# A top-2 expert layer on Trainium2: slot activations mixed ahead of one down projection

## The chip, the cores and the metric

The kernel runs on the 8 cores of one Trainium2 chip. Each core takes one of the 8 sequences (512 tokens of width 128) with a full copy of the weights; the cores exchange nothing. The metric is the device time of the slowest core in microseconds (us).

## The reference

Causal attention with 16 query heads and one key and value head, then a feed-forward layer with a shared gated network and 8 low-rank experts, of which each token takes its two best. The part that the change touches:

```python
probs = softmax(x @ gate_w.T)
vals, idx = top_k(probs, 2)
rw = vals / sum(vals, -1)                       # the two shares, they add up to 1
weight = zeros((N, E)).at[arange(N)[:, None], idx].add(rw)
common_w1 = x @ w_gate.T
common_w3 = x @ w_up.T
d1 = einsum('enr,efr->enf', einsum('nd,erd->enr', x, A1), B1) * SCALE
d3 = einsum('enr,efr->enf', einsum('nd,erd->enr', x, A3), B3) * SCALE
act = silu(common_w1[None] + d1) * (common_w3[None] + d3)
out = einsum('ne,enf->nf', weight, act) @ w_down.T
z = einsum('enf,erf->enr', act, A2)
out = out + einsum('ne,enr,edr->nd', weight, z, B2) * SCALE
```

D is 128, F is 512 (four chunks of 128), the rank R is 16, so 8 experts have 128 rank rows together. N is 512 tokens per core. All is in fp32.

## The kernel before

The 512 tokens are two halves of 256 (`a` = 0, 1; `HS` = 256), each of two tiles of 128 tokens. Attention runs in 8 rounds, four for each half; its end and the whole feed-forward layer lie after 84 us of the profile. Each engine has its program written out by hand as a sequence of calls, and they meet only in semaphores; so an instruction that waits holds up all that stands behind it on its engine.

For a half, the feed-forward layer has the tokens in columns. Eight units (`UNITS`, slot k = 0 or 1 by chunk c = 0 to 3, first all chunks of slot 0) each make the activations of one chunk for the expert that stands in this slot for each token. In order: `common(a, c)` multiplies by w_gate and w_up into PSUM; `rank_inputs(a)` makes z, the products with A1 and A3 of all experts; the routing on DVE (`first_slot`, `first_best`, `other_experts`, `second_slot`, `widen_masks`) makes masks by token, `turn_masks(a)` (PE) and `copy_masks(a)` (ACT) turn them. `mask_inputs(a)` exists twice: on DVE it multiplies z by the mask of slot 0 (four instructions, line 611), on POOL by the step from slot 0 to slot 1 (four, line 363). `update(a, t)` on PE adds the expert's part of unit t to gate and up, `gate(a, t)` on ACT takes silu, `hide(a, t)` on DVE (line 619) multiplies by up, out of PSUM. The result lies in one of four buffers `hidden[u % 4]`. `hide_high` (ACT, line 864) and `hide_rest` (DVE, line 629) cut it into a rounded part and a rest, since a matmul operand in fp32r holds fewer bits; `product` (lines 1099 to 1101) is then three matmuls, high by high, high by rest and rest by high.

Per chunk and half, `to_ranks(a, c)` makes the products with A2 and `to_outputs(a, c)` those with w_down, both for the two slots together, 512 columns wide, into one PSUM bank each (`rank_acc`, `y_acc`). At the end of a half DVE masks the ranks (`mask_ranks`, line 636), ACT copies `y_acc` out (`copy_outputs`, line 869), and `turn_back(a)` on PE multiplies the ranks by b_down (line 1188) and adds y turned by a multiplication with the identity (line 1193), for each token tile and slot. `add_outputs(a)` on DVE (lines 645 and 648) adds both slots to x, each times its share by token; SyncE stores each tile of 128 tokens when it is done (line 265).

`second_mask` (POOL, line 354) makes the mask of slot 1. POOL also cuts the weights in two during attention (`split_weights`, lines 331 and 333), w_down too, and makes the roots of the norms (`roots`, line 289), for which DVE's `refine_roots` (lines 410 and 412) and `normalise` (lines 418 to 423) wait. Line 497 (`row_max`) is an attention instruction on DVE with one input in PSUM.

## Time and profile before

| | us |
|---|---|
| median of 3 runs | 144.88 |
| all three | 144.88, 144.92, 143.38 |
| the profiled execution | 144.77 |
| its span, slowest core (core 7) | 143.0 |
| its spans, all cores | 139.8 to 143.0 |
| busy: PE, DVE, ACT, POOL | 130.9, 100.8, 91.7, 40.5 |

The profile was taken on the slowest core of one execution. Its span runs from the first to the last instruction; the execution's own time is 1.8 us longer. All stretches below are in us from the start of the span. PE is TensorE, PEld its weight loads, DVE VectorE, ACT ScalarE, POOL GpSimd, SP SyncE. A full-precision fp32 matmul (of w_raw weights or tokens, not cut in two) is two records in the trace; a transpose is one. Durations of instructions on DVE and ACT contain a start and an end that overlap with the next one: the distance from start to start tells what one costs in a row.

### The profile page before, as it was taken

Reading aid. Unit: us, or ns where it says so; the run is one execution under the profiler, and the core shown is the slowest. Engines: PE = TensorE matmul, PEld = TensorE weight load, DVE = VectorE, ACT = ScalarE, POOL = GpSimd, SP = SyncE. Lnnn points to the kernel's source line nnn. Section 1 sums busy time; section 2 is a strip of 40 time slices with the busy share of each in tenths; the row PEclk is TensorE's granted clock in tenths of the full one; section 3 lists DMA queues with packets and bytes.
Section 4 is the critical chain, followed back from the end, with each engine's and each line's share of the span. In section 5 each row is a group of like instructions: output and inputs, shape, how many; then the busy total and the mean of one; then the engine's idle time right before and its main releaser. Section 6 shows DMA issues by size and latency. Waiting matters only on the chain.

```text
span 143.0 us, 2842 instructions; the slowest of 8 cores (139.8 to 143.0 us)
## 1 busy us (share of the span) xinstructions
PE 130.9 (92%) x932; PEld 111.2 (78%) x932; DVE 100.8 (71%) x356; ACT 91.7 (64%) x246; POOL 40.5 (28%) x65
## 2 busy tenths in 40 slices
PE   6889568899999989999999999999999999799991
PEld 6668457689797967977796788679699998699881
DVE  0854779698878977957995568757646997569513
ACT  2111899797979789988689688689514751069010
POOL 4302750606044170170149500006502002900000
PEclk9999999999999999999999999999999999999999
DMA  4889300000000000000000000000000000000101
GB/s 106 185 255 287 132 2 5 0 2 0 0 5 0 0 2 5 0 0 0 2 7 0 0 0 0 5 2 0 0 5 0 0 0 5 0 0 0 39 0 39
DMA packets 4735, 3.89 MB, mean 27 GB/s; under 512 B 496, under 2 KB 3824, under 8 KB 4720
## 3 DMA queue, kind: packets, MB, share of 16 engines
q1 hardware_dynamic: 4032, 3.31, 8.1%
q10 hardware_dynamic: 688, 0.39, 1.2%
q8 instruction: 7, 0.11, 0.3%
q14 instruction: 8, 0.07, 0.2%
HBM read 3.44 MB, written 0.26 MB: 26 GB/s over the span
## 4 chain that ended last, share of the span: by engine, by line
PE 76%; DVE 9%; ACT 8%; issue 2%; DMA 2%; POOL 1%; DVEq 0%; ACTq 0%
PE psum L1058 14%; PE psum L1020 11%; PE psum L1099 7%; PE psum L1006 7%; PE psum L1101 6%; PE psum L1100 6%; PE psum L954 5%; PE psum L1008 5%; PE psum L1068 4%; ACT probs L803 3%; DMA x<-in_x 2%; PE psum L987 2%; PE psum L1041 2%; ACT probs_T L812 2%; PE psum L962 2%
## 5 line engine op out<-in xcount | busy, mean ns | idle before, releaser
L803 ACT ACTIVATE probs<-probs,neg_max 128x128 f32<-128x128 f32 (+3 forms) x64 | 35.3, 554 | 6.7 <-DVE neg_max L497 6.6
L497 DVE CUSTOM_DVE_ANT_0 probs<-psum,mask 128x128 f32<-128x128 f32 (+3 forms) x64 | 28.8, 487 | 12.6 <-PE psum L1008 12.1
L1006 PE MATMUL psum<-k_hi,q_split 128*128 128x256 f32 (+2 forms) x64 | 22.8, 368 | 2.7 <-DVE q_split L448 1.5
L812 ACT ACTIVATE probs_T<-psum 128x256 f32<-128x256 f32 (+3 forms) x32 | 22.3, 697 | 4.3 <-PE psum L1020 4.1
L1020 PE MATMUL psum<-ident,probs 128*128 128x128 f32 x160 | 22.8, 273 | 0.7 <-ACT probs_T L812 0.6
L1058 PE MATMUL psum<-probs_T,v 128*64 128x256 f32 (+1 forms) x192 | 20.8, 352 | 0.0
L1020 PEld LDWEIGHTS psum<-ident,probs 128*128 128x128 f32 x160 | 18.5, 140 | 2.7 <-issue 1.4
L1008 PE MATMUL psum<-k_lo,q_split 128*128 128x256 f32 (+2 forms) x64 | 19.9, 323 | 0.0
L1058 PEld LDWEIGHTS psum<-probs_T,v 128*64 128x64 f32 x192 | 12.4, 136 | 7.3 <-issue 2.2
L1006 PEld LDWEIGHTS psum<-k_hi,q_split 128*128 128x128 f32 x64 | 12.0, 188 | 5.5 <-issue 3.7
L298 POOL TENSOR_TENSOR q_rot<-q_cos,q_sin 128x256 f32<-128x256 f32 x6 | 5.1, 844 | 33.7 <-DVE q_sin L438 33.7
L1008 PEld LDWEIGHTS psum<-k_lo,q_split 128*128 128x128 f32 x64 | 12.1, 190 | 0.4
L803 ACT ACTIVATION_READ_ACCUMULATOR probs<-probs,neg_max 128x1 f32 x64 | 12.1, 189 | 0.0
L363 POOL TENSOR_TENSOR zm_hi<-mask_T,z_hi 128x256 fp32r<-128x256 f32 x4 | 3.6, 899 | 28.0 <-ACT mask_T L842 28.0
L954 PE MATMUL psum<-wq,xnT 128*128 128x256 f32 x32 | 10.0, 443 | 0.0
L854 ACT ACTIVATE gated<-psum 128x256 f32<-128x256 f32 x16 | 6.0, 384 | 5.9 <-PE psum L1101 5.7
L619 DVE TENSOR_TENSOR hidden<-gated,psum 128x256 f32<-128x256 f32 x16 | 6.6, 418 | 3.6 <-ACT gated L854 3.6
L869 ACT ACTIVATE yT<-psum 128x512 f32<-128x512 f32 x2 | 1.2, 598 | 11.6 <-PE psum L1101 11.6
L1068 PE MATMUL psum<-wo,heads_T 128*128 128x128 f32 x64 | 8.4, 275 | 0.0
L524 DVE TENSOR_TENSOR heads_T<-psum,inv_wide 128x512 f32<-128x512 f32 x8 | 5.5, 682 | 3.7 <-PE psum L1058 3.6
L1068 PEld LDWEIGHTS psum<-wo,heads_T 128*128 128x128 f32 x64 | 8.0, 191 | 0.0
L299 POOL TENSOR_TENSOR q_rot<-q_cos,q_sin 128x256 f32<-128x256 f32 x8 | 6.1, 759 | 6.5 <-DVE q_sin L438 6.5
(166 smaller groups left out, 291.3 us busy)
## 6 DMA issues: line engine op xcount, KB each, us to landing
wo<-in_wo SPq DMA_DIRECT2D x1, 512.0 KB, 8.1
wq<-in_wq SPq DMA_DIRECT2D x1, 256.0 KB, 6.2
w_gate<-in_w_gate SPq DMA_DIRECT2D x1, 256.0 KB, 6.7
w_up<-in_w_up SPq DMA_DIRECT2D x1, 256.0 KB, 6.8
b_gate<-in_b_gate SPq DMA_DIRECT2D x1, 256.0 KB, 7.0
b_up<-in_b_up SPq DMA_DIRECT2D x1, 256.0 KB, 7.1
w_down<-in_w_down SPq DMA_DIRECT2D x1, 256.0 KB, 7.1
a_down<-in_a_down SPq DMA_DIRECT2D x1, 256.0 KB, 7.2
```

The lines of the kernel that those rows point to most:

```text
L497: nc.vector.tensor_tensor_reduce(out=probs[s][:, h, 0:(i + 1) * P], in0=scores(n)[:, h, 0:(i + 1) * P], in1=mask[:, S - (i + 1) * P:], sca ...
L803: nc.scalar.activation(at, at, ACT.Exp, bias=neg_max[:, s, h:h + 1], scale=-1.0, accum_out=row_sum[:, s, h:h + 1]).then_inc(exp_done, 1)
L812: nc.scalar.activation(probs_T[r % 2][:, 2 * p:2 * p + 2, 0:i + 1, l * P:(l + 1) * P], turned(m).rearrange("p h (j q) -> p h j q", q=P), A ...
L954: last = nc.tensor.matmul(projected[r][:, l * 2 * P:(l + 1) * 2 * P], xnT[:, i * P:(i + 1) * P], wq[:, c * 2 * P:(c + 1) * 2 * P], start=T ...
L1006: nc.tensor.matmul(out, q, k_hi[:, 0:seen_keys(i)], start=h == 0 or not together, stop=False, skip_group_check=True)
L1008: last = nc.tensor.matmul(out, q, k_lo[:, 0:seen_keys(i)], start=False, stop=h == 1 or not together, skip_group_check=True)
L1020: last = nc.tensor.transpose(turned(m)[:, h, j * P:(j + 1) * P], probs[s][:, h, j * P:(j + 1) * P], ident[:, :])
L1058: last = nc.tensor.matmul(mixed[h * DH:(h + 1) * DH, p * HS + lo:(p + 1) * HS], v[:, j, :], probs_T[r % 2][:, 2 * p + h, j, lo:HS], start= ...
L1068: last = nc.tensor.matmul(mixed[:, l * P:(l + 1) * P], heads_T[:, (p * HT + l) * P:(p * HT + l + 1) * P], wo[:, 2 * (r % COUPLES) + p, :], ...
L1099: nc.tensor.matmul(out, w_hi[n][:, at], hi, start=start, stop=False, **more)
L1100: nc.tensor.matmul(out, w_hi[n][:, at], lo, start=False, stop=False, **more)
L1101: return nc.tensor.matmul(out, w_lo[n][:, at], hi, start=False, stop=stop, **more)
```

## The change

- Shares by token become shares by column. `shares(a)` on DVE makes the share of slot 0 alone. `turn_shares(a)` on PE turns it, spread over 128 rows, two transposes a half. `copy_shares(a)` on ACT copies it out of PSUM and makes that of slot 1 as 1 - share, two copies of 256 columns.
- `share_masks(a)` on POOL multiplies both slots' masks by their shares, two instructions of 256 columns; `mask_ranks` multiplies the ranks by these, and a further DVE instruction adds both slots.
- `weigh(a, t)` on POOL multiplies each unit's `hidden` by its share, eight instructions a half; `mix_hidden(a, c)` on DVE adds slot 1 to slot 0, four a half. `weigh` of slot 1 writes one of two `weighted` buffers, which `mix_hidden` frees two chunks later. `hide(a, t)` also waits now until the unit four before it is weighed, since it overwrites its buffer.
- `to_outputs(a, c)` takes the mixed chunk as the stationary operand and w_down as it is, in full fp32: two matmuls of 128 columns with the outputs by token. `add_ranks(a)` adds b_down by the ranks, two matmuls, and `add_outputs(a)` adds each token tile to x, one instruction a tile. `turn_back`, `copy_outputs` and the cutting of w_down in two are gone; so are the waits of `hide_high` and `hide_rest` for `to_outputs`.
- POOL's `mask_inputs(a)` now waits until DVE's is done (`zm_ready`), where it waited for z.
- In the second half all four `to_ranks` stand ahead of all four `to_outputs`, and `add_outputs(0)` goes ahead of `hide_rest(1, 6)`.

```diff
-        cut_names = names[:-1]
+        cut_names = [n for n in names if n not in ("w_down", "b_down")]
...
             def mask_inputs(a):
-                pool.wait_ge(z_ready, 2 * a + 2)
                 pool.wait_ge(mask_T_ready, a + 1)
+                pool.wait_ge(zm_ready, 4 * (a + 1))
...
+            def share_masks(a):
+                pool.wait_ge(share_T_ready, a + 1)
+                pool.wait_ge(mask1_T_ready, a + 1)
+                pool.wait_ge(probs_turned, STEPS - 1)
+                for k in range(2):
+                    last = pool.tensor_tensor(mask_shared[a][:, k, :], mask_T[:, a, k + 1, :],
+                                              share_T[k][:, half(a)], ALU.mult)
+                last.then_inc(mask_shared_ready, 1)
+
+            def weigh(a, t):
+                u, (c, k) = NU * a + t, UNITS[t]
+                pool.wait_ge(hidden_ready, u + 1)
+                if k == 0 and a == 1:
+                    pool.wait_ge(y_done, c + 1)
+                if k == 1:
+                    wait_reuse(pool, hidden_mixed, FC * a + c - 1)
+                pool.tensor_tensor(weighted[c % 2][:, :] if k else mixed_hidden[c], hidden[u % 4][:, :],
+                                   share_T[k][:, half(a)], ALU.mult).then_inc(hidden_weighted, 1)
...
             mask_inputs(0)
             second_mask(0)
             roots(1, tiles(1), 4)
+            share_masks(0)
+            for t in range(NU):
+                weigh(0, t)
             mask_inputs(1)
             second_mask(1)
+            share_masks(1)
+            for t in range(NU):
+                weigh(1, t)
...
             def hide(a, t):
                 wait_reuse(dve, hid_ready, u - 3)
+                wait_reuse(dve, hidden_weighted, u - 3)
...
+            def mix_hidden(a, c):
+                dve.wait_ge(hidden_weighted, NU * a + UNIT_AT[c, 1] + 1)
+                nc.vector.tensor_tensor(mixed_hidden[c], mixed_hidden[c], weighted[c % 2][:, :], ALU.add) \
+                    .then_inc(hidden_mixed, 1)
...
             hide_rest(0, 4)
             hide(0, 7)
+            mix_hidden(0, 0)
             first_best(1, 0)
             other_experts(1)
             second_slot(1)
             hide_rest(0, 5)
+            mix_hidden(0, 1)
             first_best(1, 1)
             widen_masks(1)
             split_ranks(1)
             shares(1)
             hide_rest(0, 6)
+            mix_hidden(0, 2)
             hide_rest(0, 7)
+            mix_hidden(0, 3)
             mask_inputs(1)
             mask_ranks(0)
             for t in range(NU):
                 hide(1, t)
                 if t >= 2:
                     hide_rest(1, t - 2)
+                if t >= FC + 2:
+                    mix_hidden(1, t - FC - 2)
+            add_outputs(0)
             hide_rest(1, NU - 2)
-            add_outputs(0)
+            mix_hidden(1, FC - 2)
             hide_rest(1, NU - 1)
+            mix_hidden(1, FC - 1)
             mask_ranks(1)
             add_outputs(1)
...
             def to_outputs(a, c):
-                pe.wait_ge(hid_ready, NU * a + UNIT_AT[c, 1] + 1)
+                pe.wait_ge(hidden_mixed, FC * a + c + 1)
...
-                product(y_acc, "w_down", c, hi, lo, c == 0, c == FC - 1).then_inc(y_done, 1)
+                    last = nc.tensor.matmul(out_ps[a][:, l, :], mixed_hidden[c][:, l * P:(l + 1) * P],
+                                            w_raw["w_down"][:, c * D:(c + 1) * D], start=(c == 0 and l == 0),
+                                            stop=False, skip_group_check=True)
+                last.then_inc(y_done, 1)
...
             update(1, 3)
+            add_ranks(0)
             update(1, 4)
             update(1, 5)
             update(1, 6)
             update(1, 7)
-            turn_back(0)
             to_ranks(1, 0)
-            to_outputs(1, 0)
             to_ranks(1, 1)
-            to_outputs(1, 1)
             to_ranks(1, 2)
             to_ranks(1, 3)
+            to_outputs(1, 0)
+            to_outputs(1, 1)
             to_outputs(1, 2)
             to_outputs(1, 3)
-            turn_back(1)
+            add_ranks(1)
```

## Rows read from the trace of the kernel before

**Rows 1.** The page's busy times and its chain that ended last.

```profile
PE 130.9 (92%) x932; PEld 111.2 (78%) x932; DVE 100.8 (71%) x356; ACT 91.7 (64%) x246; POOL 40.5 (28%) x65
...
PE 76%; DVE 9%; ACT 8%; issue 2%; DMA 2%; POOL 1%; DVEq 0%; ACTq 0%
```

**Rows 2.** The chain by time: start us, us, engine, tensor and line; masks, closing work.

```profile
119.28 0.45 PE psum L1121 x4
119.76 0.61 ACT mask_T L842
...
122.65 0.88 DVE zm_lo L611
123.52 0.04 issue
123.57 0.39 PE psum L1099
...
139.12 0.52 PE psum L1193 x4
```

**Rows 3.** Stretches, A:B and its length, busy us (instructions) of each engine, granted clock.

```profile
core 7: us, PE busy (x) PEld busy (x) DVE busy (x) ACT busy (x) POOL busy (x), PEclk, DMA share, GB/s
...
112.20:119.70 7.50, 7.37 (x51) 6.62 (x50) 7.25 (x32) 3.49 (x13) 0.00 (x0) 1.00 0.00 0
119.70:123.50 3.80, 2.81 (x19) 2.35 (x17) 3.04 (x4) 0.60 (x1) 3.00 (x4) 1.00 0.02 4
123.50:138.80 15.30, 15.23 (x101) 14.01 (x102) 8.46 (x23) 6.45 (x18) 1.30 (x2) 1.00 0.03 9
```

**Rows 4.** PE's timeline (start us, us, instruction): after the masks, closing matmuls, w_down.

```profile
123.57 0.39 PE L1099 MATMUL psum<-zm_hi,b_gate_hi 128*128 128x256 f32 x1 [1.05 <-DVE zm_lo L611]
...
130.80 1.06 PE L1188 MATMUL psum<-b_down,ranks 128*128 128x128 f32 x8
131.70 1.06 PE L1193 MATMUL psum<-ident,yT 128*128 128x128 f32 x8
...
134.66 0.39 PE L1099 MATMUL psum<-hid_hi,w_down_hi 128*128 128x512 f32 x1
134.89 0.39 PE L1100 MATMUL psum<-hid_lo,w_down_hi 128*128 128x512 f32 x1
```

**Rows 5.** Timelines of POOL and DVE: alone at 97.9 and 131.8, together at 120.5.

```profile
97.91 0.73 POOL L363 TENSOR_TENSOR zm_hi<-mask_T,z_hi 128x256 fp32r<-128x256 f32 x1 [17.23 <-ACT mask_T L842]
98.59 0.74 POOL L363 TENSOR_TENSOR zm_lo<-mask_T,z_lo 128x256 fp32r<-128x256 f32 x1
...
120.46 0.43 DVE L611 TENSOR_TENSOR zm_hi<-mask_T,z_hi 128x256 fp32r<-128x256 f32 x1 [0.77 <-ACT mask_T L842]
120.50 0.98 POOL L363 TENSOR_TENSOR zm_hi<-mask_T,z_hi 128x256 fp32r<-128x256 f32 x1 [10.76 <-ACT mask_T L842]
120.80 0.96 DVE L611 TENSOR_TENSOR zm_lo<-mask_T,z_lo 128x256 fp32r<-128x256 f32 x1
121.45 0.91 POOL L363 TENSOR_TENSOR zm_lo<-mask_T,z_lo 128x256 fp32r<-128x256 f32 x1
121.69 0.96 DVE L611 TENSOR_TENSOR zm_hi<-mask_T,z_hi 128x256 fp32r<-128x256 f32 x1
...
131.82 0.76 DVE L629 TENSOR_TENSOR hid_lo<-hidden,hid_hi 128x256 fp32r<-128x256 f32 x2
```

**Rows 6.** The same timelines: DVE with one PSUM input, without POOL and beside it.

```profile
68.39 0.69 DVE L497 CUSTOM_DVE_ANT_0 probs<-psum,mask 128x512 f32<-128x512 f32 x1
...
77.18 0.69 DVE L497 CUSTOM_DVE_ANT_0 probs<-psum,mask 128x512 f32<-128x512 f32 x1
...
77.48 1.28 POOL L333 TENSOR_TENSOR w_down_lo<-w_down,w_down_hi 128x512 fp32r<-128x512 f32 x1
```

**Rows 7.** The same timelines: root, root products, first and last hide_rest of the full stretch.

```profile
108.99 0.75 POOL L289 TENSOR_TENSOR norm_tmp<-norm_tmp,minus_half 128x2 f32<-128x2 f32 x1 [6.98 <-DVE norm_tmp L403]
...
109.83 0.15 DVE L410 TENSOR_TENSOR norm_tmp<-norm_tmp 128x2 f32<-128x2 f32 x1
...
112.17 0.42 DVE L629 TENSOR_TENSOR hid_lo<-hidden,hid_hi 128x256 fp32r<-128x256 f32 x1
...
118.94 0.75 DVE L629 TENSOR_TENSOR hid_lo<-hidden,hid_hi 128x256 fp32r<-128x256 f32 x2
```

**Rows 8.** DVE's timeline after the masks: hide(1, 4) and the last addition.

```profile
129.29 0.42 DVE L619 TENSOR_TENSOR hidden<-gated,psum 128x256 f32<-128x256 f32 x1
...
140.69 0.35 DVE L648 SCALAR_TENSOR_TENSOR x<-psum,share,x 128x128 f32<-128x128 f32 x1
```

More of the change, by code:

```diff
@@ L156, in layer @@
         gap, ratio = sb("gap", [P, NT]), sb("ratio", [P, NT])
-        share = sb("share", [P, 2, NT])
+        share = sb("share", [P, NT])
         mask_wide = sb("mask_wide", [P, 2, HT, E * R])
@@ L174, in layer @@
         hid_lo = [sb(f"hid_lo{c}", [P, 2, HS], f32r) for c in range(FC)]
-        yT = sb("yT", [P, 2, HS])[:, :, :]
-        ranks = sb("ranks", [P, 2, HS])[:, :, :]
+        mixed_hidden = [probs[3][:, c // 2, (c % 2) * HS:(c % 2 + 1) * HS] for c in range(FC)]
+        weighted = [sb(f"weighted{k}", [P, HS]) for k in range(2)]
+        mask_shared = [probs[2][:, a, :].rearrange("p (k s) -> p k s", k=2) for a in range(HALVES)]
+        share_T = [t.rearrange("p m d -> p (m d)") for t in (q_cos[:, :, :], q_sin[:, :, :])]
+        ranks = sb("ranks", [P, 2, HS])
         psum = ctx.enter_context(nc.psum_tensor("psum", [P, 8, S], fp32))
@@ L245, in layer @@
         y_done = sem("y_done")
-        ranks_masked, yT_ready, y_turned, result_ready, stored = (
-            sem(n) for n in ("ranks_masked", "yT_ready", "y_turned", "result_ready", "stored"))
+        share_turned, share_T_ready, mask_shared_ready, hidden_weighted, hidden_mixed = (sem(n) for n in (
+            "share_turned", "share_T_ready", "mask_shared_ready", "hidden_weighted", "hidden_mixed"))
+        ranks_masked, ranks_ready, summed, result_ready, stored = (
+            sem(n) for n in ("ranks_masked", "ranks_ready", "summed", "result_ready", "stored"))
         block = ctx.enter_context(nc.Block())
@@ L1164, in to_outputs @@
             def to_outputs(a, c):
-                pe.wait_ge(hid_ready, NU * a + UNIT_AT[c, 1] + 1)
+                pe.wait_ge(hidden_mixed, FC * a + c + 1)
                 if c == 0:
                     if a == 0:
+                        pe.wait_ge(expert_loaded["w_down"], 16)
                         pe.wait_ge(probs_T_ready, STEPS)
                     else:
-                        pe.wait_ge(yT_ready, 1)
-                hi, lo = (h[c][:, :, :].rearrange("p k s -> p (k s)") for h in (hid_hi, hid_lo))
@@ L1174, in to_outputs @@
-                product(y_acc, "w_down", c, hi, lo, c == 0, c == FC - 1).then_inc(y_done, 1)
-            def turn_back(a):
-                pe.wait_ge(expert_loaded[names[-1]], 16)
-                pe.wait_ge(ranks_masked, a + 1)
-                pe.wait_ge(mask_T_ready, 2)
-                pe.wait_ge(z_ready, 4)
-                wait_reuse(pe, result_ready, HT * a)
-                for l in range(HT):
-                    for k in range(2):
-                        nc.tensor.matmul(out_ps[l][:, k, :], ranks[:, k, l * P:(l + 1) * P], w_raw["b_down"][:, :],
-                                         start=(k == 0), stop=False, skip_group_check=True)
-                pe.wait_ge(yT_ready, a + 1)
-                for l in range(HT):
-                    for k in range(2):
-                        last = nc.tensor.matmul(out_ps[l][:, k, :], yT[:, k, l * P:(l + 1) * P], ident[:, :],
-                                                start=False, stop=True, skip_group_check=True)
-                    last.then_inc(y_turned, 1)
+                        pe.wait_ge(mask_T_ready, 2)
@@ L1197, in _, with add_ranks @@
+            def add_ranks(a):
+                pe.wait_ge(expert_loaded["b_down"], 16)
+                pe.wait_ge(ranks_ready, a + 1)
+                for l in range(HT):
+                    last = nc.tensor.matmul(out_ps[a][:, l, :], ranks[:, 0, l * P:(l + 1) * P],
+                                            w_raw["b_down"][:, :], start=False, stop=True, skip_group_check=True)
+                last.then_inc(summed, 1)
             pe.wait_ge(ident_ready, 2)
```

56 lines of the change are left out of this document (33 added, 23 removed).

## The prediction

> **What bounds the kernel now.** I read the page first, for the busy shares and the chain that ended last, then the chain by time, then a table of stretches, and only then the instructions of PE, DVE and POOL around the edit. PE is busy for 92% of the span and holds 76% of the chain, so at first sight anything taken from PE is time [rows 1]. The chain by time shows the exception. From 119.76 it leaves PE: ACT copies the masks, DVE makes four masked rank inputs, and only at 123.57 does PE go on with the first update of the second half, after 1.05 us without work [rows 2, 4]. From there it stays on PE to 139.6, then two outputs are added on DVE and stored. The table of stretches says how near DVE is to being the bound: in 112.2 to 119.7 it is busy 7.25 of 7.50 us, almost as much as PE with 7.37; in 123.5 to 138.8 PE has 15.23 of 15.30 and DVE only 8.46; POOL has 0.00 and 1.30 in these two [rows 3]. Before the masks PE and DVE are co-critical, after them PE alone, and POOL is free in both.
>
> **What PE saves.** A w_down product is three 512-column matmuls at 0.23 from start to start, 0.69 us; four a half are 2.76. The closing work of a half is four matmuls by b_down and four by the identity, eight records each in 0.90, so 0.22 a matmul and 1.79 a half [rows 4]. In their place come eight full-precision 128-column matmuls by w_down and two by b_down, ten at 0.22: 2.2. The two share transposes go by the mask transposes, four in 0.45 [rows 2]: 0.22. So PE goes from 4.55 to 2.45 a half, 4.2 us less over both. The granted clock is 1.00 in all of these stretches [rows 3].
>
> **What the others get.** POOL gets ten multiplications a half, 256 columns wide: two share masks and eight weighings. DVE gets four additions (mix_hidden) and one of ranks a half, and loses one tiny share and half of its output additions. ACT gets two copies a half for one of 512 columns; it has gaps around them, so they cost nothing, except 0.3 to the first rounded copy of hidden, which DVE takes up while it waits for the next gate. The w_down split, of which the row at 77.48 is the second half [rows 6], leaves POOL far ahead of its 17.23 us without work before 97.91 [rows 5]: nothing.
>
> **The price of the port.** A POOL multiplication alone is 0.68 from start to start, a DVE one with both inputs in SBUF 0.34. Where both run back to back each goes to 0.88, as a pair in alternation: 0.34 for DVE and about 0.55 in which DVE stands still [rows 5]. A DVE instruction with one input in PSUM isn't touched: 0.69 both with and without POOL at work [rows 6]. So hide (PSUM) runs on beside a weighing, and hide_rest and mix_hidden (both inputs in SBUF) wait for one. The trace shows this for 256 columns only; for the tiny selection and root instructions with two SBUF inputs the bounds are 0 and 0.55 each, and I take about 0.4 where a POOL instruction runs there, since a hold is ended by the other engine's instruction and not by the length of one's own. The Trainium skill, "SBUF — State Buffer", section "Who interferes with whom", says that a DVE instruction with two SBUF inputs and a GpSimd instruction that reads SBUF shut each other out for a whole instruction. The trace agrees for 256 columns with 0.88 for 0.34; by the rule the tiny ones would pay as well, and no row here shows that. If they pay nothing, the sum below is 1.0 lower.
>
> **First step: up to the end of DVE's masked inputs of half 1 (123.51 before).** The queue on DVE from 112.17 to 119.6 is full [rows 3, 7]. POOL does its root at about 109.2 to 109.95 (108.99 before, later by the 0.22 of the transposes on PE), then two share masks to 111.3, then the weighings.
> - The two small root products on DVE meet the share masks; 0.22 for PE's shift and 0.2 for these waits put the end of x normalised at 112.6, 112.17 before: +0.43.
> - Four mix_hidden at 0.34: +1.36. One share fewer: -0.07.
> - Weighings 2 to 5 run until about 116. Between two of them DVE has one hide (0.34) to hide behind, the rest of the 0.55 is a wait: about 0.21, four times: +0.85.
> - Weighings 6 and 7 wait for mix_hidden 0 and 1, which release the two weighted buffers, so they fall among the selection steps: 0.4 each: +0.8.
> - DVE had 0.77 idle before the masked inputs [rows 5]; now it comes late: -0.77.
> - POOL now waits for DVE's four masked inputs, so these take 4 x 0.34 + 0.05 = 1.41 for 3.05: -1.64.
> Sum +0.96, end at 124.5. PE doesn't decide here: to_ranks and to_outputs of half 0 wait for hide_rest and mix_hidden, and its last common products end at about the same time.
>
> **Second step: from that end, D, to the last addition (141.04 - 123.51 = 17.53 before) [rows 2, 8].** POOL has four masked inputs, the second mask and two share masks ahead of its first weighing: seven at 0.68 is 4.8, with three DVE instructions in between 5.6, so weighing 0 ends at D+6.3. hide 4 overwrites hidden 0 and now waits for it: D+6.4 (D+5.8 before). From there a turn of hide (0.34 on DVE beside POOL) and hide_rest (0.34 alone) is 0.9: hide 6 at 8.1, hide_rest 4 ends at 9.0. mix 0 needs weighing 4 (9.6) and finds weighing 5 on the port: ends at 10.55. hide 7 ends 10.9, hide_rest 5 after weighing 6 at 11.55, mix 1 at 11.9, the two output additions of half 0 12.45, hide_rest 6 after weighing 7 at 12.95, mix 2 13.3, hide_rest 7 13.6. PE has only 7.3 us of work after D before to_ranks(1, 0) and then waits. After hide_rest 7: to_ranks(1, 3) 0.69, four to_outputs at 0.445 (1.78), add_ranks 0.45, 0.25 for the last matmul's end and the release, two additions 0.63: 13.65 + 3.8 = D+17.45. So -0.1: of PE's savings after D (2.9 us) nothing is left, since the end moved from PE to POOL and DVE. I leave PE's clock at its upper level, since it is granted 1.00 in the stretches with gaps too (2.81 of 3.80 us busy in 119.7 to 123.5) [rows 3].
>
> **Sum.** +0.96 - 0.1 = +0.9 on a profiled span of 143.0. That execution's own time is 144.77, near the median 144.88. So 145.8.
>
> **The rivals.**
> - *The port costs less and the second half runs ahead.* For it: contention is a matter of phase, DVE's first masked input beside POOL took 0.43 [rows 5]. If DVE never waits, the first step is 0.96 - 0.85 - 0.8 - 0.2 = -0.9; in the second, weighing 0 ends at D+5.5, each next one 0.7 later, hide_rest 7 at about D+12.2, -1.4. 142.6. Against it: where both ran in a row, three of three paid. Chance 0.2.
> - *PE sets the whole time.* Then its 4.2 us come off, and with the masked inputs 1.64 shorter its 1.05 us wait too: 139.6. It needs POOL to finish fifteen instructions after D in less than PE's remaining work (12.3 us, less the final outputs); alone they take 10.2, then the last mix, output and addition. Chance 0.05.
> - *The port costs more (the slower one, well past the forecast).* Place: DVE's queue between 110 and 121. If every one of eight weighings and two share masks holds DVE for its whole 0.55, that is 5.5 against the 1.9 in my sum: +3.6 more, 149.4; half of the difference is 147.6. It decides as soon as DVE's waits there pass about 2.4 us, which puts the change over 1%. For it: DVE has no slack there. Against it: hide and the PSUM readers in between. Chance 0.25.
>
> **How the numbers follow.** My forecast with its own range of 144.4 to 146.8 has 0.5. The range over all reaches down to near the first rival's price and up to half of the third's: 142.9 to 147.5; outside lie PE alone, the bottom of the first rival and the top of the last. About 1% (1.45 us) is what a measurement of this kernel can tell from no change. Faster by over 1%: the first two rivals less their weak part, 0.2. Slower by over 1%: the third and the upper edge of my forecast, 0.33. The rest, 0.47, is within 1%.
>
> **What would show it.** Right: PE's busy time falls by about 4 us and its idle time in the last 40 us rises by more; hide_rest's mean goes from 0.42 to 0.6 or more; DVE's masked inputs take 0.42 each; update(1, 0) starts at 124 to 125; to_ranks(1, 0) waits for hid_lo; the chain runs through POOL's weighings. Wrong: the chain stays on PE after the masks, POOL is idle between weighings of half 1, or update(1, 0) starts before 123.

## The result, and the profile after

| | before | after |
|---|---|---|
| median | 144.76 | 150.34 |
| ratio to before, 95% interval | | 1.038 (1.033 to 1.043) |
| spans of the cores in the profiled execution | 139.8 to 143.0 | 145.2 to 148.2 |

The changed kernel is 5.6 us slower. The forecast was 145.8 with a range of 142.9 to 147.5, so the side was right and the size was not: it was about six times what I had forecast. Executions in which some cores ran at a lower clock from beginning to end are left out of all that follows; where a profile holds such cores, only its other cores are read.

PE, whose work falls by 4.2 us at the upper clock, has the same busy time as before, and more of its span is idle. The page of the kernel after, its first and second part, for [rows 1]:

```profile
PE 130.6 (88%) x920; PEld 109.9 (74%) x920; DVE 105.5 (71%) x360; ACT 92.0 (62%) x248; POOL 53.0 (36%) x83
...
PEclk9977999999999999999999999999999599998579
```

The last row is the new thing: the granted clock, in tenths, drops once about 116 us and again over the last slices. (The first drop is on this core alone and costs nothing in the first stretch below, 26.98 us for 26.96 to 26.97 on the others, since DVE sets the pace there.) The same in a table of stretches of that core (core 5), for [rows 3]; the columns are the stretch, its length, busy us (instructions) of PE, PEld, DVE, ACT and POOL, then the granted clock, the DMA share and GB/s:

```profile
111.40:119.70 8.30, 6.74 (x38) 5.97 (x37) 8.07 (x25) 3.54 (x14) 4.48 (x6) 0.79 0.00 0
119.70:124.80 5.10, 5.00 (x36) 4.30 (x35) 4.97 (x17) 1.33 (x5) 0.75 (x1) 1.00 0.01 3
124.80:134.10 9.30, 7.82 (x64) 7.48 (x63) 6.24 (x14) 5.33 (x15) 9.08 (x12) 1.00 0.00 1
134.10:144.10 10.00, 8.24 (x32) 6.35 (x32) 5.71 (x12) 0.42 (x1) 2.65 (x4) 0.66 0.05 13
```

DVE is full until the masked inputs, as before. Behind them PE isn't any more (7.82 of 9.30), POOL is (9.08 of 9.30), and in the last 10 us PE works again most of the time but at a mean clock of 0.66.

To compare all cores I cut each trace at four points that both kernels have: the start of the first common product (`common(0, 0)`), the end of DVE's last masked input of half 1 (D), the end of the last addition to x, and the end of the span. The medians over the eight cores, all in us and read from the start and duration of these instructions:

| stretch | before | forecast | after |
|---|---|---|---|
| first: to D | 24.86 | 25.82 | 26.97 |
| second: D to the last addition | 17.53 | 17.45 | 19.32 |
| third: to the end of the span | 1.97 | 1.97 | 3.07 |
| sum | 44.36 | 45.24 | 49.36 |

The first stretch is within 0.04 us the same on all cores of a kernel; the second is within 0.03 us before and from 18.8 to 19.9 after. What lies ahead of the first stretch isn't changed and starts it at 96.96 and 97.37. So 5.0 of the 5.6 us are in these three rows, and all three have a part in them.

**First stretch.** Timelines (start us, us, instruction) in the normalisation of half 1 and at the masked inputs, for [rows 5, 7]: first DVE's of the kernel before, then DVE's and POOL's of the kernel after.

```profile
111.26 0.16 DVE L418 TENSOR_SCALAR norm_tmp<-norm_tmp 128x2 f32<-128x2 f32 x1
111.45 0.17 DVE L420 TENSOR_TENSOR rstd<-norm_tmp 128x2 f32<-128x2 f32 x1
111.66 0.61 DVE L423 TENSOR_SCALAR xn<-x,mean_var,rstd 128x128 f32<-128x128 f32 x2
```

```profile
109.28 0.69 DVE L444 TENSOR_TENSOR norm_tmp<-norm_tmp 128x2 f32<-128x2 f32 x1
110.01 0.67 DVE L446 TENSOR_TENSOR norm_tmp<-norm_tmp 128x2 f32<-128x2 f32 x1
110.60 0.41 DVE L653 TENSOR_TENSOR hidden<-gated,psum 128x256 f32<-128x256 f32 x1
110.93 0.45 DVE L452 TENSOR_SCALAR norm_tmp<-norm_tmp 128x2 f32<-128x2 f32 x1
111.42 0.65 DVE L454 TENSOR_TENSOR rstd<-norm_tmp 128x2 f32<-128x2 f32 x1
112.11 1.39 DVE L457 TENSOR_SCALAR xn<-x,mean_var,rstd 128x128 f32<-128x128 f32 x2
...
118.05 0.60 DVE L608 SCALAR_TENSOR_TENSOR rest<-pick,logits 128x16 f32<-128x16 f32 x1
...
124.33 0.42 DVE L644 TENSOR_TENSOR zm_lo<-mask_T,z_lo 128x256 fp32r<-128x256 f32 x1
```

```profile
109.22 0.74 POOL L379 TENSOR_TENSOR probs<-mask_T,q_cos 128x256 f32<-128x256 f32 x1
109.92 0.75 POOL L379 TENSOR_TENSOR probs<-mask_T,q_sin 128x256 f32<-128x256 f32 x1
110.61 2.81 POOL L391 TENSOR_TENSOR probs<-hidden,q_cos 128x256 f32<-128x256 f32 x4
```

The first root product works on two elements a row and took 0.15 before [rows 7]; beside POOL's share masks and weighings it takes 0.69, and `rstd` and `rest` 0.65 and 0.60 in the same way. The first two end at 109.97 and 110.68, just behind POOL's share masks, which end at 109.96 and 110.67: a hold costs what the other engine's instruction has left, whatever the size of one's own. The `hide` between them, with one input in PSUM, takes 0.41. What is given back is the time of the four masked inputs, 0.42 each without POOL beside them, 0.95 before in three of four [rows 5].

**Second stretch.** PE's timeline from the first of its two long gaps to its last products:

```profile
134.06 0.50 PE L1146 MATMUL psum<-hid_hi,a_down_hi 128*128 128x512 f32 x1 [1.48 <-DVE hid_lo L662]
134.40 0.40 PE L1147 MATMUL psum<-hid_lo,a_down_hi 128*128 128x512 f32 x1
...
136.78 0.80 PE L1146 MATMUL psum<-hid_hi,a_down_hi 128*128 128x512 f32 x1 [1.74 <-DVE hid_lo L662]
137.38 0.63 PE L1147 MATMUL psum<-hid_lo,a_down_hi 128*128 128x512 f32 x1
137.80 0.63 PE L1148 MATMUL psum<-hid_hi,a_down_lo 128*128 128x512 f32 x1
...
141.00 2.64 PE L1223 MATMUL psum<-w_down,probs 128*128 128x128 f32 x16
143.48 0.61 PE L1246 MATMUL psum<-b_down,ranks 128*128 128x128 f32 x4
```

PE waits 1.48 us and then 1.74 us for the rest of hidden, as forecast. What follows is not as forecast: from start to start a 512-column product costs 0.43, not 0.23 [rows 4]. That is the lower clock level, 1.2 GHz for 2.4, in the nine products before the final sixteen records, and in part of those. The clock falls in this stretch on all eight cores. The Trainium skill, "TensorE: Matmul & The Clock Gate", "Part 1: The HAM clock gate", has these same two levels; the trace agrees with 0.43 to 0.23.

**Third stretch.** The last two stores were issued 0.38 us apart, 0.64 before. The slowest of the four stores took 3.0 us to land on core 5 and 2.3 to 2.6 on the other cores; before, no store took longer than 1.7. The rows for that line on core 5, and two of what the DMA queues moved there from 144.6 us on:

```profile
L271 SPq DMA_DIRECT2D out<-x x4: 332/388/429, 137.3 to 144.8; - x4
...
DMA to landing us min/median/max: 1.6/1.6/3.0
...
q1 hardware_dynamic: 288, 0.13, 12.6%
q14 instruction: 1, 0.01, 2.6%
```

The last row matters. The two stores are 288 packets, and one transfer of 8 KB of the queue that the profile calls "instruction" lies among them. On core 5 it runs from 145.78 to 147.29, and the last nine packets of the stores start only when it has ended. It is so on all eight cores: the 8 KB take 0.52 to 1.51 us, and nine packets come behind them. The two stores of half 0 show that the distance alone doesn't do it: they are issued 0.39 us apart, have no such transfer among them, and land in 1.54 to 1.66 us.

### The profile page after: what moved, and what is told of

Its sections match the earlier page's. It is cut to its first block and busy times, and to the rows that moved or that the text cites. A ratio compares the mean times of both kernels' runs of the same rounds, so it can differ in the third digit from the quotient of the medians.

```text
span 148.2 us, 2849 instructions; the slowest of 8 cores (145.2 to 148.2 us)
## 1 busy us (share of the span) xinstructions
PE 130.6 (88%) x920; PEld 109.9 (74%) x920; DVE 105.5 (71%) x360; ACT 92.0 (62%) x248; POOL 53.0 (36%) x83
## 5 line engine op out<-in xcount | busy, mean ns | idle before, releaser
L1055 PE MATMUL psum<-k_lo,q_split 128*128 128x256 f32 (+2 forms) x64 | 19.9, 323 | 0.0
L304 POOL TENSOR_TENSOR q_rot<-q_cos,q_sin 128x256 f32<-128x256 f32 x6 | 5.1, 843 | 33.7 <-DVE q_sin L472 33.7
L370 POOL TENSOR_TENSOR zm_hi<-mask_T,z_hi 128x256 fp32r<-128x256 f32 x4 | 2.9, 732 | 26.1 <-DVE zm_lo L644 26.1
L662 DVE TENSOR_TENSOR hid_lo<-hidden,hid_hi 128x256 fp32r<-128x256 f32 x16 | 8.4, 527 | 0.1
L391 POOL TENSOR_TENSOR weighted<-hidden,q_sin 128x256 f32<-128x256 f32 x8 | 6.3, 794 | 5.4 <-DVE probs L679 4.6
```

Source lines behind the costliest of these rows:

```text
L391: pool.tensor_tensor(weighted[c % 2][:, :] if k else mixed_hidden[c], hidden[u % 4][:, :], share_T[k][:, half(a)], ALU.mult).then_inc(hidd ...
L662: nc.vector.tensor_tensor(hid_lo[c][:, k, :], hidden[u % 4][:, :], hid_hi[c][:, k, :].bitcast(fp32), ALU.subtract).then_inc(hid_ready, 1)
L1055: last = nc.tensor.matmul(out, q, k_lo[:, 0:seen_keys(i)], start=False, stop=h == 1 or not together, skip_group_check=True)
```

## The experiments

Each is read by the three stretches, medians of the cores. A ratio is the time over that of the kernel before; the changed kernel has 1.038.

### The first stretch: is it the port?

The kernel before, with nothing but idle work on POOL:

```diff
             roots(1, tiles(1), 4)
+            for n in range(10):
+                pool.tensor_tensor(spare[n][:, :], mask[:, 0:HS], mask[:, HS:S], ALU.mult)
             mask_inputs(1)
```

> The kernel before, with ten idle multiplications of 128x256 added on POOL right behind the root of half 1, where the changed kernel has its two share masks and eight weighings; no instruction waits for them, their results are not used, and all else is as in the kernel before. They run about 109.7 to 117. Theory (the port alone): DVE's root products, normalisation, hide_rest and selection wait for them; DVE had no slack from 112.2 to 119.7, so the end of the masked inputs comes 2 to 3.5 us later than in the kernel before, and the time is 146.5 to 148. Rival (the edges of the new work, not the port): under 0.8 us later.

The first stretch was 27.67 on core 4 and 28.7 to 29.0 on cores 2, 3 and 5, for 24.86: 2.8 to 4.1 us more. The ratio is 1.036 (1.026 to 1.046), as much as that of the whole change, from instructions that nobody waits for and that read only a constant mask; the times, 148.81 to 150.50, lie above the 146.5 to 148 expected. POOL's and DVE's timelines on core 4:

```profile
108.27 7.49 POOL L371 TENSOR_TENSOR spare<-mask 128x256 f32<-128x256 f32 x10
...
108.39 0.63 DVE L413 TENSOR_TENSOR norm_tmp<-norm_tmp 128x2 f32<-128x2 f32 x1
109.06 0.67 DVE L415 TENSOR_TENSOR norm_tmp<-norm_tmp 128x2 f32<-128x2 f32 x1
109.65 0.41 DVE L622 TENSOR_TENSOR hidden<-gated,psum 128x256 f32<-128x256 f32 x1
...
111.15 1.39 DVE L426 TENSOR_SCALAR xn<-x,mean_var,rstd 128x128 f32<-128x128 f32 x2
112.46 0.97 DVE L632 TENSOR_TENSOR hid_lo<-hidden,hid_hi 128x256 fp32r<-128x256 f32 x1
```

They are the changed kernel's durations: 0.63 and 0.67 for the root products, 1.39 for the normalisation. The rival, that the new edges make the loss, falls as an explanation of its size.

The four cores differ in one thing, and it isn't the port. DVE's instructions lie within 0.02 us at the same places on cores 4 and 5 up to the masked inputs; there core 5 waits 2.09 us for its masks and core 4 0.77. The clock differs. In the stretches, then DVE's first masked input, first core 4, then core 5:

```profile
115.00:118.40 3.40, 3.13 (x18) 2.72 (x19) 3.23 (x16) 1.77 (x7) 0.76 (x1) 1.00 0.00 0
...
121.84 0.42 DVE L614 TENSOR_TENSOR zm_hi<-mask_T,z_hi 128x256 fp32r<-128x256 f32 x1 [0.77 <-ACT mask_T L845]
```

```profile
115.00:118.40 3.40, 3.40 (x15) 3.11 (x14) 3.16 (x17) 1.15 (x4) 0.09 (x1) 0.51 0.00 0
...
122.47 0.43 DVE L614 TENSOR_TENSOR zm_hi<-mask_T,z_hi 128x256 fp32r<-128x256 f32 x1 [2.09 <-ACT mask_T L845]
```

So the port's price is 2.8 us, that of core 4, whose clock stays at 1.00. The other 1.0 to 1.3 us on cores 2, 3 and 5 are the lower clock of PE, granted 0.5 for 3.4 us on each of them, and only core 4 kept its clock. PE had waited alike before it fell: busy 1.96 of the 3.00 us up to 115.0 on core 5, 1.92 on core 4.

The counterpart takes the reads away and leaves the edges: in half 0 POOL's ten multiplications only write zeros, so this kernel leaves out what the experts add to half 0.

```diff
+                    if a == 0:
+                        last = pool.memset(mask_shared[a][:, k, :], 0.0)
+                        continue
...
+                if a == 0:
+                    pool.memset(weighted[c % 2][:, :] if k else mixed_hidden[c], 0.0).then_inc(hidden_weighted, 1)
+                    return
```

> The changed kernel, but the ten POOL multiplications of half 0 (two share masks, eight weighings) only set the same tiles to zero; so the expert layer's contribution is left out for half 0. All waits stay, POOL reads no SBUF there and is done sooner. Theory (the port): without reads DVE is not held: root products, last scaling and normalisation take 2.3 us as before, no tiny instruction takes 0.6, and the end of DVE's masked inputs comes 2.5 to 3.5 us earlier than in the changed kernel, at or under the value of the kernel before. Rival (the four additions and the waits for buffers): 1 us at most.

The first stretch was 23.85, 3.1 us less than in the changed kernel and 1.0 less than before. The ratio is still 1.017 (1.011 to 1.023), as the other two stretches stay long: 19.98, with a mean granted clock of 0.83 on most cores, and 3.11. DVE's timeline, the same instructions as above:

```profile
110.38 0.16 DVE L450 TENSOR_TENSOR norm_tmp<-norm_tmp 128x2 f32<-128x2 f32 x1
...
112.08 0.60 DVE L463 TENSOR_SCALAR xn<-x,mean_var,rstd 128x128 f32<-128x128 f32 x2
```

The memsets are also shorter than the multiplications (0.31 for 0.74 us), so this run doesn't separate reads from duration on POOL; the run before it does not need that, since its extra work has no edge at all. Together they say: without POOL's hold the change's other terms sum to a gain of about 1.0 us, and the hold costs about 3, 2.8 in the first of these runs and 3.1 in the second.

Then the place. I let POOL wait until x is normalised:

```diff
             roots(1, tiles(1), 4)
-            share_masks(0)
+            pool.wait_ge(xn2_ready, NT)
             for t in range(NU):
                 weigh(0, t)
+            share_masks(0)
```

> The changed kernel, but POOL waits for the normalised x of half 1 before its first weighing, and makes the share masks of half 0 after the weighings. In the changed kernel the two root products, the last scaling and the two normalisations on DVE took 4.1 us beside POOL, 2.3 us in the kernel before. Theory (the port holds DVE in this chain, and the chain sets the end of DVE's masked inputs): the chain goes back to 2.3 to 2.5 us; the weighings now start 2 us later and hide(0, 4) waits for the first, so of the 1.7 us some 0.5 comes back as a wait: the stretch from the first common product to the end of the masked inputs is 1.0 to 1.5 us shorter, the time 149 for 150.3. Rival (not the port but the buffers: hide waits for weighings and mix for both): the later weighings cost as much as they give, no gain, or up to 1 us slower.

The rival had the size: 27.30 for 26.97, ratio 1.042 (1.034 to 1.051). The normalisation did go back to 0.16, 0.16 and 0.60, and the holds came back behind it. DVE's timeline of this kernel:

```profile
110.85 0.60 DVE L458 TENSOR_SCALAR xn<-x,mean_var,rstd 128x128 f32<-128x128 f32 x2
111.38 0.41 DVE L663 TENSOR_TENSOR hid_lo<-hidden,hid_hi 128x256 fp32r<-128x256 f32 x1
112.51 0.42 DVE L654 TENSOR_TENSOR hidden<-gated,psum 128x256 f32<-128x256 f32 x1 [0.72 <-POOL probs L391]
...
115.22 1.20 DVE L577 SCALAR_TENSOR_TENSOR eq<-logits,best,order 128x8 f32<-128x8 f32 x2
...
120.73 0.81 DVE L595 TENSOR_SCALAR mask_wide<-pick_step 128x256 f32<-128x256 f32 x1
```

hide(0, 4) now waits 0.72 for its buffer, the selection takes 1.20 for 0.36 and the widened mask 0.81 for 0.28. Of the 1.9 us that the normalisation gave, the rival's waits for buffers took only the 0.72; the rest of the 2.2 that came back are holds. On a full queue it doesn't matter which instruction is held; the holds have to be fewer or fall where DVE is idle.

### The second stretch: waits or clock?

```diff
+            fill(6)           # identity by identity into an unused PSUM bank
             to_ranks(1, 0)
+            fill(6)
             to_ranks(1, 1)
+            fill(2)
             to_ranks(1, 2)
```

> The changed kernel with 14 idle multiplications by the identity on PE (6, 6 and 2, 0.22 us each at the upper clock) ahead of the first three to_ranks of half 1, where PE waited 1.48 and 1.74 us; nothing else is changed. Theory (the clock: in the changed kernel every core is granted 0.5 for 3.4 us or more in the last 15 us, and products there go from 0.23 to 0.43 us): the clock stays at 1.00 to the end, the stretch from DVE's masked inputs to the last addition falls from 19.3 us (median of the cores) to 17.5 to 17.9, the time by 1.4 to 1.8 us. Rival (PE's waits for DVE and POOL are the cost, the lower clock falls into waits anyway): the stretch stays at 19 or grows by the fill.

17.96 (17.91 to 17.97 over the eight cores) for 19.32, with 3.1 us more work on PE. Two executions took 148.06 and 148.62; no ratio with an interval belongs to them. The stretches of the gaps and behind them:

```profile
133.10:137.40 4.30, 3.88 (x29) 3.36 (x28) 3.67 (x8) 1.77 (x5) 3.54 (x5) 1.00 0.01 2
137.40:142.80 5.40, 5.30 (x33) 4.47 (x33) 3.57 (x9) 0.00 (x0) 0.74 (x1) 1.00 0.10 27
```

and the same places of the changed kernel, where PE is busy 1.08 of 4.30 us and what follows runs at 0.50:

```profile
132.50:136.80 4.30, 1.08 (x5) 0.50 (x4) 3.67 (x8) 1.65 (x5) 3.52 (x5) 0.86 0.01 2
136.80:141.20 4.40, 4.40 (x10) 3.19 (x11) 2.43 (x7) 0.00 (x0) 0.73 (x1) 0.50 0.10 30
```

DVE and POOL do the same in both; only the clock differs. It costs 1.36 us by the medians, 0.9 to 1.9 by core, and the waits alone leave the stretch at 17.96, 0.4 over the kernel before.

Next, what makes the waits. The three mask instructions of POOL go behind its weighings:

```diff
             mask_inputs(1)
-            second_mask(1)
-            share_masks(1)
             for t in range(NU):
                 weigh(1, t)
+            second_mask(1)
+            share_masks(1)
```

> The changed kernel, but POOL makes the second mask and the two share masks of half 1 behind its eight weighings (only the masking of the ranks waits for them), not ahead of them. Theory (from the end of DVE's masked inputs on, POOL's queue sets the pace): the first weighing comes 2.1 to 2.4 us earlier, hide_rest 7 too, PE's gaps ahead of to_ranks go below 1 us and its clock stays at 1.00: the stretch from the masked inputs to the last addition falls from 19.3 to 15.5 to 16.5, the time by 2.8 to 3.8. Rival (the alternation of hide, hide_rest, mix and weighing sets the pace, and the queue ahead of it hides behind PE's updates): 0.5 us or less.

17.4 on five cores, 19.3 to 19.4 on three; ratio 1.022 (1.012 to 1.032). On the five the clock stays up, on the other three it falls all the same, so the two causes can be seen apart here too: the clock makes 1.9 between them, and without it the move brings 0.6 against the filled kernel. Expected was 15.5 to 16.5, 2.8 to 3.8 off. The weighings did start earlier, but the three instructions now hold the last hide_rest and mix. DVE's timeline on core 3:

```profile
135.88 0.95 DVE L679 TENSOR_TENSOR probs<-probs,weighted 128x256 f32<-128x256 f32 x1
136.75 0.95 DVE L662 TENSOR_TENSOR hid_lo<-hidden,hid_hi 128x256 fp32r<-128x256 f32 x1
137.62 0.95 DVE L679 TENSOR_TENSOR probs<-probs,weighted 128x256 f32<-128x256 f32 x1
```

Neither theory had that: as in half 0, the hold moved with the work.

The order on PE, each to_outputs of half 1 behind its to_ranks:

```diff
             to_ranks(1, 0)
+            to_outputs(1, 0)
             to_ranks(1, 1)
+            to_outputs(1, 1)
...
-            to_outputs(1, 0)
-            to_outputs(1, 1)
```

> The changed kernel, but on PE each to_outputs of half 1 stands right behind the to_ranks of its chunk, as in the kernel before, and not all four behind the last to_ranks. Theory (part of the loss after DVE's masked inputs is work that stands behind the wait when it could fill it): three of the four pairs of products (1.3 us at the upper clock) move into PE's gaps, which also end sooner, so the clock falls less: the stretch from the masked inputs to the last addition goes from 19.3 to 16.8 to 17.8. Rival (each to_outputs waits for its mix on DVE and holds up the next to_ranks): no gain, 19.

18.2 on four cores and 19.4 to 20.3 on four, where 16.8 to 17.8 was expected; ratio 1.035 (1.031 to 1.038), no gain to speak of. Real work in the gaps keeps the clock up on half of the cores only, and by itself brings nothing (18.2 to the filled kernel's 17.96). The last hide_rest ends at D+14.2 as in the changed kernel; to_ranks(1, 3) now stands behind to_outputs(1, 2) and starts at D+14.7, and no product is left to cover the masking of the ranks on DVE, for which PE waits 0.89 us ahead of add_ranks.

### The third stretch

Two runs. One transfer for both last tiles:

```diff
-            for i in range(NT):
+            for i in range(HT):
                 sp.wait_ge(result_ready, i + 1)
                 sp.dma_start(out_dram[i * P:(i + 1) * P, :], x[:, i, :]).then_inc(stored, 16)
+            sp.wait_ge(result_ready, NT)
+            sp.dma_start(out_dram[HT * P:, :].rearrange("(i p) d -> p i d", p=P), x[:, tiles(1), :]) \
+                .then_inc(stored, 16)
...
```

> The changed kernel, but SyncE stores both token tiles of half 1 with one transfer of 128 KB in place of two of 64 KB. In the changed kernel the last two stores were issued 0.3 us apart and one took 2.5 to 3.0 us to land, 1.5 to 1.7 in the kernel before, where they were 0.64 apart; the end of the span came 3.1 us after the last addition (median of the cores) for 2.0. Theory (two transfers bunched on the same 16 engines): with one transfer the end comes 2.0 to 2.5 us after the last addition, the time falls by 0.6 to 1.1. Rival (the additions end together, and any 128 KB stored at once land this late): 3.0 as it is.

3.07, as in the changed kernel; the 128 KB landed in 2.8 us. Ratio 1.037 (1.025 to 1.050). So it isn't that there are two transfers. The 8 KB of the instruction queue lie among these packets too, on all eight cores, with eight packets behind them. Then the same two stores, further apart: PE finishes tile 0 before it begins tile 1, each in a PSUM bank of its own.

```diff
+                for l in range(HT):
+                    for c in range(FC):
+                        nc.tensor.matmul(last_ps[l], mixed_hidden[c][:, at], w_down chunk c, ...)
+                    nc.tensor.matmul(last_ps[l], ranks[:, 0, at], w_raw["b_down"][:, :], ...).then_inc(summed, 1)
```

> The changed kernel, but the last five products of half 1 on PE go tile by tile (four chunks and the ranks of tile 0, then those of tile 1, each tile in a PSUM bank of its own) and each tile is added and stored when it is ready: the two last stores are then 0.9 to 1.1 us apart and not 0.3. Theory (the transfers are slow to land because they come together): each lands in 1.5 to 1.7 us, the end of the span is 2.0 us after the last addition for 3.1, the time 1.0 lower. Rival (the late landing comes from something else at the end, such as what the other cores store): 3.0 as it is.

1.99, and no store took longer than 1.7 us; the ratio was 1.032 (1.024 to 1.040), the second stretch 19.65. The last two stores are issued 1.12 us apart. The theory holds in its result, 1.1 us, but not as the cause: here the 8 KB of the instruction queue start at most 0.11 us before the last packet of the stores has ended, and no packet comes behind them, as in the kernel before. As all cores' stores are spread in this run, it doesn't speak against the rival either.

What separates the two is the kernel of the next experiment, which has the same two stores 0.38 us apart and no transfer of the instruction queue at its end. On the four cores that count neither takes longer than 1.65 us, and its third stretch is 2.23 to 2.25. Its rows for the stores, on core 0:

```profile
L271 SPq DMA_DIRECT2D out<-x x4: 333/390/432, 134.7 to 142.0; - x4
...
DMA to landing us min/median/max: 1.5/1.6/1.6
```

So of the 1.1 us the two stores close together cost 0.3, mostly since SyncE is still issuing the first when the second is due, and the transfer among their packets 0.8. When that transfer starts no run of mine set; that it was what held the packets is read from the traces, not from an edit that moves it alone.

### Without the mixing on DVE

```diff
-                nc.vector.tensor_tensor(mixed_hidden[c], mixed_hidden[c], weighted[c % 2][:, :], ALU.add)
...
-                    last = nc.tensor.matmul(out_ps[a][:, l, :], mixed_hidden[c][:, l * P:(l + 1) * P], ...)
+                    for k, h in enumerate((mixed_hidden[c], weighted[c])):
+                        last = nc.tensor.matmul(out_ps[a][:, l, :], h[:, l * P:(l + 1) * P], ...)
```

> The changed kernel without the four additions a half on DVE: POOL weighs both slots into tiles of their own, and PE multiplies both by w_down into the same sum (16 full-precision products a half for 8). PE gets 1.8 us a half more, DVE 1.34 less, and no weighing waits for an addition. Theory (DVE and the port set the pace, PE has slack): the end of DVE's masked inputs comes 1.5 to 2.2 us earlier, the stretch after it gets shorter too, 17 to 18.5 for 19.3, with fewer gaps on PE. Rival (PE's added work counts): the first stretch gains under 0.7 and the second grows by 1.8.

The first stretch was 26.49 and 26.51 on the two cores whose clock stayed at 1.00 in it, 27.12 and 27.32 on the two where it fell for a while (mean 0.94); the second was 17.91. The one time that counts is 148.42, beside 143.66 to 145.29 for the kernel before. The first number is a miss: four additions fewer give 0.5 us where the clock stays, not 1.5 to 2.2, and the rival's under 0.7 was right. The second is no proof of the theory either, since PE's added work fills its gaps and keeps the clock, as the idle multiplications did with 17.96.

### All together

Four moves, no arithmetic changed: the shares of half 0 are turned and its share masks and first weighing made ahead of POOL's root, while DVE has idle time; the share masks of half 1 go behind the weighings, the second mask stays; each to_outputs of half 1 behind its to_ranks; the last chunk tile by tile in two banks. POOL's part of the edit:

```diff
+            share_masks(0)
+            weigh(0, 0)
             roots(1, tiles(1), 4)
-            share_masks(0)
-            for t in range(NU):
+            for t in range(1, NU):
                 weigh(0, t)
             mask_inputs(1)
             second_mask(1)
-            share_masks(1)
             for t in range(NU):
                 weigh(1, t)
+            share_masks(1)
...
```

> The changed kernel with four moves and no arithmetic changed: turn_shares(0) and copy_shares(0) ahead of the first common products' successors and share_masks(0) and the first weighing ahead of POOL's root; the share masks of half 1 behind its weighings (the second mask stays ahead); to_outputs of half 1 each behind its to_ranks; the last chunk and the ranks tile by tile into two PSUM banks, so that the tiles are ready 0.45 us apart. Theory (port, clock and bunched stores each by itself): 1.0 to 1.5 us off the first stretch (three of ten POOL instructions leave the full part of DVE's queue), 19.3 to 16.5 in the second, 3.1 to 2.0 to 2.5 at the end: 145.0 to 146.5, no better than the kernel before within 1%. Rival (the losses replace one another): 148 or more.

| | first | second | third | ratio (95%) |
|---|---|---|---|---|
| before | 24.86 | 17.53 | 1.97 | |
| after | 26.97 | 19.32 | 3.07 | 1.038 (1.033 to 1.043) |
| four moves | 25.74 | 17.30 | 2.00 | 1.003 (1.000 to 1.006) |
| four moves, no mixing | 25.26 | 18.18 | 1.96 | 1.007 (1.003 to 1.011) |
| four moves, mixing in half 1 only | 25.27 | 17.81 | 1.99 | |

All eight cores lie within 0.05 us in each column of the four moves, and the granted clock is 1.00 on all of them up to the last addition, so the clock no longer plays a part. The first stretch, the end and the time came out as expected; the second gained 2.0 and not 2.8. The losses add up, they don't replace one another. What stays is 0.9 in the first stretch. Against the 23.85 without reads, the hold by the seven weighings that are left costs about 1.9. The two other versions:

> The kernel with the four moves and without the additions on DVE, both slots summed by PE as in the kernel with that change alone. Theory: against the kernel with the four moves another 1.3 to 2 us off the first stretch and 0 to 1 off the second: 142.5 to 144.5, at or under the kernel before. Rival (PE is the bound again, with 3.6 us of work added): no better than with the four moves alone.

Here the rival was right: the first stretch gained 0.5, not 1.3 to 2, and the second grew by 0.9. PE is the bound again as soon as it has the doubled products: PE waits only twice in the second stretch, 0.91 and 0.80 us.

> The kernel with the four moves, but in half 0 the two slots are summed by PE (without additions on DVE), in half 1 mixed on DVE. Measured with the four moves: 25.74 us from the first common product to the end of DVE's masked inputs, 17.30 from there to the last addition, 2.04 to the end; with PE summing in both halves 25.26, 18.18, 1.93; the kernel before 24.86, 17.53, 1.97. Theory (DVE is the bound of the first stretch, PE of the second when it has all the products): 25.3, 17.3 to 17.7, 2.0, the time within 0.3% of the kernel before. Rival (PE's added work of half 0 shows behind the masks as well): 18.2 in the second stretch.

The first stretch kept the 0.5, the second lost 0.5, between theory and rival: the sum is 45.07 for 45.04, no gain. The one time that counts is 145.12, those of the kernel before beside it 144.72 to 145.28. I have no version that beats the kernel before.

## Why the prediction missed

Its side was right, and so was the mechanism that it had: the end moves from PE to DVE and POOL, which share a port, and nothing of PE's 4.2 us is left. Two further mechanisms, the clock and the end, were missing. The sizes, term by term, in the order of the prediction:

- **What PE saves.** Right from start to start: the full-precision products cost 0.11 a record where the clock was up, and the records left, at the distances of the kernel before, add up to 4.2 us less. The sign that I had named for it failed: PE's busy time did not fall by about 4 us (130.6 for 130.9), and the lower clock explains only a part. With four moves and the clock at 1.00, PE is busy 38.75 us in the first two stretches for 40.25, 1.5 less. A record lasts longer than the distance to the next one (0.28 us for 0.12), so each break in the row adds to the busy time; that this is the rest isn't shown.
- **First stretch, the terms without the port** (mixing +1.36, share -0.07, idle time -0.77, masked inputs -1.64, and 0.22 from PE's shift): 23.96 by my sum, 23.85 measured with the memsets. Right as a sum; of the terms, DVE's four masked inputs in 1.4 and no idle time ahead of them can be read by themselves.
- **First stretch, the port: the first failed step.** I had 0.2 + 0.85 + 0.8 = 1.85; it is 26.97 - 23.85 = 3.1, or 2.8 by the idle work. The term for the normalisation was the one that was far off: 0.43 forecast; the end of x normalised is 9.98 us after common(0, 1) for 7.85, 2.1 more. I let two root products wait once each. In fact six instructions wait, as most need the one before and POOL starts its next multiplication in between; the chain of small dependent instructions pays nearly one hold per link. I had also taken the scaling and the normalisation, with one tensor input and both ends in SBUF, as free: they took 0.45 and 0.7 each for 0.16 and 0.3. By the rule of the Trainium skill that I had set beside my rows ("SBUF — State Buffer", "Who interferes with whom"), the tiny instructions pay like the wide ones, and the trace agrees with 0.69 for 0.15. The upper side of my bounds for tiny instructions with two inputs, 0.55 each, was the right value. The mean of hide_rest, for which I had named 0.6 or more, is 0.53 (0.42 before): the holds fell on others.
- **Second stretch, the pace.** D+17.45 forecast, 17.96 with the clock kept up: 0.5 short, in a chain of some twenty steps. hide 6 was to start at D+8.1 and did at D+8.33; mix 0 was to end at D+10.55 and did at D+10.83; the rest built up behind it.
- **Second stretch, the clock: the second failed step.** I left it at 1.00, on the ground that one stretch with 1 us of idle PE had kept it. That stretch is no bound for one in which PE is busy 1.08 of 4.30 us. Cost: 19.32 - 17.96 = 1.36.
- **The end: the third failed step,** one that I hadn't written down as a step. I took the time from the last addition to the end as it was, 1.97; it is 3.07. The change makes both tiles' additions come together (0.2 us apart) and with them the stores (0.38 for 0.64): 0.3. Their last packets then come behind an 8 KB transfer of the instruction queue: 0.8. Before, that transfer starts when the last packets are through or almost so. That it falls among them now is a matter of a few tenths of a us and of where that transfer lies, and nothing in the rows that I had read told it.

Forecast 0.9, first stretch 1.15, pace 0.5, clock 1.36, end 1.1: 5.0, as in the three stretches. The rival "the port costs more" was right for the port alone (the waits pass the 2.4 us that it named; with 1.15 more the time is 147.0, it put half of its worst case at 147.6), but the range above it knew only one mechanism. Clock and end weren't among the rivals, and each was readable beforehand as a question: how idle does PE get, and what else do the DMA queues move when the last stores run?

## What to carry to other kernels

Work given to an idle POOL is not free when DVE is full: count for each POOL multiplication that reads SBUF up to one hold of DVE, about 0.5 us, whichever DVE instruction without an input in PSUM meets it (ten cost 3 us here), and put it where DVE waits for something else; moving it along a full queue changes nothing. When an edit takes work off PE and makes it wait for others, price the lower clock for all that follows the gaps, as a case of its own, and compare core by core, since some cores keep it and some don't. And when a last store lands late, look at the queues before blaming the store: here a transfer of the instruction queue stood among its packets.

## What the hardware showed that I had not expected

- Ten POOL instructions without any edge, reading a constant, made the kernel 3.6% slower: 2.8 us by the port, and on three of four cores 1.0 to 1.3 more by PE's clock.
- A DVE instruction of two elements a row waits 0.5 us for the port like one of 256, and a scaling with one tensor input (128x2) does too, 0.45 for 0.16.
- PE's clock fell although no single gap was longer than 1.75 us, and whether it fell differed from core to core in one execution (five cores of eight kept it in the kernel with the masks last), while the work on them was the same.
- A store of 64 KB landed in 1.5 to 1.7 us, also with another 0.38 us ahead of it. With one 8 KB transfer of the instruction queue among the packets of the two, it landed in 2.3 to 3.0 us in the changed kernel: eight or nine of 288 packets start only when the 8 KB, 0.5 to 1.5 us long, are through.
